# Sums of a graph kernel's edge steps: one report from TensorE for two or four steps in place of one for each

## The edit

`sum_tile` waits for free banks and reports only once per group of steps: a group is two steps in two banks in the softmax loops, four steps in one bank in the filter loop (4 x 128 columns), four steps in two banks in the plain loop (4 x 256 columns). The report adds the number of steps in the group, so the semaphore's count at a group's end is what it was. VectorE before an add, and GpSimd before a gather, wait for the end of the step's group. The softmax loops keep four banks (two groups), the filter loop has three banks (three groups, 12 steps), the plain loop six banks (three groups, 12 steps). The last group ends with the last real step.

```diff
@@ -746,7 +746,7 @@
                                 cutoff_part(2)
 
 
-        def gather_batches(pool, table, width, rows, gathered, summed_tile, picks_read=None):
+        def gather_batches(pool, table, width, rows, gathered, summed_tile, sums, picks_read=None):
 
 
             def gather(n, u):
@@ -755,7 +755,7 @@
                 for q in range(G):
                     if not is_step(n, q):
                         continue
-                    pool.wait_ge(summed_tile, summed(n - RING, q))
+                    pool.wait_ge(summed_tile, sums.done(n - RING, q))
                     at = src_idx[:, n * G + q:n * G + q + 1]
                     nc.gpsimd.indirect_dma_start(out=rows[:, u, q, 0:width], out_offset=None, in_=table,
                                                  in_offset=bass.IndirectOffsetOnAxis(ap=at, axis=0)).then_inc(gathered[u], 16)
@@ -807,26 +807,49 @@
 
             return (j + RING) * G + q + 1
 
-        def sum_tile(pe, j, q, onehot, rows, summed_tile, added, width, turn=4):
+        class Sums:
+
+            def __init__(self, width, group, first_bank, count):
+                self.width, self.group, self.first_bank = width, group, first_bank
+                self.in_bank = min(group, 512 // width)
+                self.banks_of_group = group // self.in_bank
+                self.groups = count // self.banks_of_group
+
+            def area(self, t):
+
+                bank = self.first_bank + t // self.group % self.groups * self.banks_of_group + t % self.group // self.in_bank
+                at = t % self.in_bank * self.width
+                return banks[:, bank, at:at + self.width]
+
+            def end(self, t):
+
+                return min(t // self.group * self.group + self.group, REAL)
+
+            def done(self, n, q):
+
+                if n < 0:
+                    return summed(n, q)
+                return RING * G + self.end(n * G + q)
+
+        def sum_tile(pe, j, q, onehot, rows, summed_tile, added, sums):
 
             if not is_step(j, q):
                 return
-            pe.wait_ge(added, j * G + bank_free(q, turn))
-            nc.tensor.matmul(banks[:, 2 + q % turn, 0:width], onehot, rows, start=True, stop=True).then_inc(summed_tile, 1)
-
-        def bank_free(q, turn):
-
-            before = q - turn if q >= turn else max(e for e in range(G) if e % turn == q) - G
-            return before + 5
-
-        def add_tile(dve, j, q, block, summed_tile, added, width, turn=4):
+            t = j * G + q
+            if t % sums.group == 0:
+                pe.wait_ge(added, max(0, t - (sums.groups - 1) * sums.group) + 4)
+            ins = nc.tensor.matmul(sums.area(t), onehot, rows, start=True, stop=True)
+            if t + 1 == sums.end(t):
+                ins.then_inc(summed_tile, t % sums.group + 1)
+
+        def add_tile(dve, j, q, block, summed_tile, added, sums):
 
             if not is_step(j, q):
                 return
-            dve.wait_ge(summed_tile, summed(j, q))
+            dve.wait_ge(summed_tile, sums.done(j, q))
             dve.wait_ge(added, j * G + q + 4)
-            at = acc[:, bass.ds(block, 1), 0:width].squeeze(1)
-            nc.vector.tensor_tensor(at, at, banks[:, 2 + q % turn, 0:width], ALU.add).then_inc(added, 1)
+            at = acc[:, bass.ds(block, 1), 0:sums.width].squeeze(1)
+            nc.vector.tensor_tensor(at, at, sums.area(j * G + q), ALU.add).then_inc(added, 1)
 
         def softmax_edges(tag, table, row_w, sum_w, heads, node_work=None):
 
@@ -838,6 +861,7 @@
             slope = ATT0_SLOPE if many else ATT2_SLOPE
             GH = G * heads
             ring_w = max(row_w, sum_w)
+            tile_sums = Sums(sum_w, 2, 2, 4)
             st = ExitStack()
             with st:
                 rows = edge_rows if many else sb(st, f"{tag}_rows", [P, RING, G, ring_w])
@@ -887,7 +911,7 @@
                 with nc.Block() as blk:
                     @blk.gpsimd
                     def _(pool):
-                        gather_batches(pool, table, row_w, rows, gathered, summed_tile, cutoff_picked if many else None)
+                        gather_batches(pool, table, row_w, rows, gathered, summed_tile, tile_sums, cutoff_picked if many else None)
 
                     @blk.sync
                     def _(sp):
@@ -975,7 +999,7 @@
                                 nc.scalar.activation(weight[:, u, :], power[:, 0, :], ACT.Exp).then_inc(exp_ready, 1)
                                 act.wait_ge(hot_ready, n + 1)
                                 act.wait_ge(exp_ready, n + 1)
-                                act.wait_ge(summed_tile, summed(n - 2, G - 1))
+                                act.wait_ge(summed_tile, tile_sums.done(n - 2, G - 1))
                                 for q in range(G):
                                     nc.scalar.activation(weighted_hot[:, u % 2, q, :], hot[:, u, q, :], ACT.Copy, scale=weight[:, u, q:q + 1]).then_inc(weighted, 1)
 
@@ -1092,7 +1116,7 @@
                             else:
                                 pe.wait_ge(weighted, j * G + q + 1)
                                 by = weighted_hot[:, u % 2, q, :]
-                            sum_tile(pe, j, q, by, rows[:, u, q, 0:sum_w], summed_tile, added, sum_w)
+                            sum_tile(pe, j, q, by, rows[:, u, q, 0:sum_w], summed_tile, added, tile_sums)
 
                         def pick_cutoff():
                             for h in range(2):
@@ -1333,7 +1357,7 @@
                                 b, b_last = blocks[G], blocks[G + 1]
 
                             def add(q):
-                                add_tile(dve, j, q, blocks[q], summed_tile, added, sum_w)
+                                add_tile(dve, j, q, blocks[q], summed_tile, added, tile_sums)
 
                             rescale(j, blocks[0])
                             add(0)
@@ -1434,7 +1458,7 @@
                          "attn_ready", "we_attn_psum", "we_attn_ready"))
 
                     by_bank = ((0, 0, 3, 0), (1, 3, 6, 0), (0, 6, 7, 3), (1, 7, 8, 3))
-                sum_banks = 3 if filtered else 4
+                tile_sums = Sums(width, 4, 2, 3) if filtered else Sums(width, 4, 0, 6)
                 columns = banks[:, 5, 0:P] if filtered else banks[:, 6, 0:P]
                 we_attn = banks[:, 5, P:P + EDGE_DIM]
                 node = node_work(st, logit_part) if filtered else node_work(st)
@@ -1442,7 +1466,7 @@
                 with nc.Block() as blk:
                     @blk.gpsimd
                     def _(pool):
-                        gather_batches(pool, table, width, rows, gathered, summed_tile)
+                        gather_batches(pool, table, width, rows, gathered, summed_tile, tile_sums)
 
                     if not filtered:
                         @blk.sync
@@ -1578,7 +1602,7 @@
                                 else:
                                     pe.wait_ge(gathered[u], arrived(j, u))
                                 pe.wait_ge(hot_ready, j + 1)
-                            sum_tile(pe, j, q, hot[:, u % 2, q, :], rows[:, u, q, :], summed_tile, added, width, sum_banks)
+                            sum_tile(pe, j, q, hot[:, u % 2, q, :], rows[:, u, q, :], summed_tile, added, tile_sums)
 
                         if filtered:
                             turn_scaled(0, 0)
@@ -1680,7 +1704,7 @@
                             b = blocks[G]
 
                             def add(q):
-                                add_tile(dve, j, q, blocks[q], summed_tile, added, width, sum_banks)
+                                add_tile(dve, j, q, blocks[q], summed_tile, added, tile_sums)
 
                             if filtered and inside(j + 2):
                                 logit_products(j + 2, u2)
```

## What the kernel has to compute

```python
# layers 0 and 2 (softmax): weights are a softmax over the edges of one destination
e = jnp.exp(alpha - m[dst]);  denom = segment_sum(e, dst);  attn = segment_sum(Vh[src] * (e / denom[dst]), dst)
# layer 1 (filter): the weight of an edge is a 128-vector made from its attributes
agg = segment_sum(h[src] * (edge_attr * C[:, None]), dst)
# layer 3 (plain): the product with both degrees' roots, taken out of the sum by the kernel
agg = segment_sum(xw[src] * norm[:, None], dst)
```

## Baseline

| | |
|---|---|
| time, median of 3 runs | 4828.72 us (4824.78 to 4830.54) |
| profiled execution: its time, its span | 4832.31 us, 4830.5 us |
| busy, share of the span: TensorE matmul / VectorE / GpSimd / ScalarE | 73% / 70% / 66% / 42% |
| 120 to 1260 us (first softmax loop): TensorE / VectorE / GpSimd busy | 900.46 / 1014.41 / 820.19 us |
| 1580 to 2350 us (filter loop): the same | 533.25 / 558.33 / 546.13 us |
| 2350 to 3600 us (end of the filter loop, second softmax loop) | 954.20 / 926.54 / 921.45 us |
| 3700 to 4830 us (plain loop) | 660.38 / 541.92 / 813.70 us |
| waits of the `e_rows` gathers at the loops' starts (on instructions of TensorE's queue, L1542 and L1044) | 289.2 + 32.5 us, 3 times |

### Its profile

The page is one execution under the profiler, slowest core; times in us unless marked ns, Lnnn a source line. Parts: engine busy times, 40 slices in busy tenths (PEclk is TensorE's granted clock), DMA queues, the critical chain, the costliest instruction groups (busy, mean ns, idle before and its releaser), DMA issues. The chain is left out here.

```text
span 4830.5 us, 67869 instructions
## 1 busy us (share of the span) xinstructions
PE 3521.0 (73%) x13714; PEld 2529.0 (52%) x13714; DVE 3361.3 (70%) x9601; ACT 2019.0 (42%) x5849; POOL 3206.9 (66%) x3425
## 2 busy tenths in 40 slices
PE   8887777778798766676766588888888555555555
PEld 5555555555654555555555355555555444444444
DVE  7799989999833677777777477777777444444444
ACT  2466666666543433333333466666666000000000
POOL 1477777777200377777777577777777577777776
PEclk9877887777899788888888677777777677777777
DMA  3244444544300444444443234444444233333333
GB/s 117 89 138 139 137 137 139 139 140 138 91 16 3 117 124 125 127 126 125 125 125 108 80 110 114 113 113 114 114 114 110 80 111 112 111 112 112 112 112 101
DMA packets 345411, 539.66 MB, mean 112 GB/s; under 512 B 75656, under 2 KB 237483, under 8 KB 345035
## 3 DMA queue, kind: packets, MB, share of 16 engines
q0 software_dynamic: 146080, 385.23, 28.7%
q1 hardware_dynamic: 191467, 142.70, 10.4%
q10 hardware_dynamic: 7488, 7.72, 0.5%
HBM read 505.27 MB, written 30.07 MB: 111 GB/s over the span
## 5 line engine op out<-in xcount | busy, mean ns | idle before, releaser
L760 POOL DMA_INDIRECT e_rows<-table,src_idx x2490 | 2357.0, 947 | 1079.7 <-issue 529.0
L829 DVE TENSOR_TENSOR acc<-acc,banks 128x273 f32 (+3 forms) x3320 | 1294.9, 390 | 806.7 <-PE banks L815 630.5
L815 PE MATMUL banks<-e_rows,e_hot 128*128 128x128 f32 (+1 forms) x3320 | 989.6, 441 | 703.4 <-DMA e_rows<-table,src_idx 440.7
L815 PEld LDWEIGHTS banks<-e_rows,e_hot 128*128 128x128 f32 x3320 | 754.2, 257 | 931.4 <-DMA e_rows<-table,src_idx 482.8
L760 POOL DMA_INDIRECT edge_rows<-table,src_idx x830 | 799.7, 964 | 255.5 <-issue 186.5
L815 PE MATMUL banks<-edge_rows,e_hot 128*128 128x273 f32 x1660 | 696.5, 549 | 18.9 <-DVE edge_rows L1277 17.5
L815 PE MATMUL banks<-e_rows,e_weighted_hot 128*128 128x257 f32 x1660 | 652.9, 527 | 13.5 <-ACT e_weighted_hot L980 12.9
L944 ACT ACTIVATE e_apart<-const,dst_loc 128x128 bf16<-128x128 f32 x1664 | 505.9, 389 | 16.1 <-PEq L538 9.1
L815 PEld LDWEIGHTS banks<-e_rows,e_weighted_hot 128*128 128x128 f32 x1660 | 372.0, 253 | 107.2 <-issue 28.5
L815 PEld LDWEIGHTS banks<-edge_rows,e_hot 128*128 128x128 f32 x1660 | 370.4, 254 | 101.2 <-DVE edge_rows L1277 23.1
L980 ACT ACTIVATE e_weighted_hot<-e_hot,e_weight 128x128 f32<-128x128 f32 x832 | 254.4, 388 | 9.8 <-issue 1.1
(11 more groups left out here) (314 smaller groups left out, 4946.9 us busy)
## 6 DMA issues: line engine op xcount, KB each, us to landing
e_edge_in<-in_edge_attr SPq DMA_DIRECT2D x830, 80.0 KB
e_rows<-table,src_idx POOLq DMA_INDIRECT x2490
e_node_rows<-node_line SPq DMA_DIRECT2D x104, 256.0 KB, 3.5
edge_rows<-table,src_idx POOLq DMA_INDIRECT x830
table<-n_row SPq DMA_DIRECT2D x49, 132.0 KB, 1.7
table<-fn_row ACTq DMA_DIRECT2D x49, 129.0 KB
X<-in_x SPq DMA_DIRECT2D x1, 6272.0 KB
values<-table SPq DMA_DIRECT2D x49, 128.0 KB, 2.0
```

What stands on the lines that cost most here:

```text
L760: nc.gpsimd.indirect_dma_start(out=rows[:, u, q, 0:width], out_offset=None, in_=table, in_offset=bass.IndirectOffsetOnAxis(ap=at, axis=0)) ...
L815: nc.tensor.matmul(banks[:, 2 + q % turn, 0:width], onehot, rows, start=True, stop=True).then_inc(summed_tile, 1)
L829: nc.vector.tensor_tensor(at, at, banks[:, 2 + q % turn, 0:width], ALU.add).then_inc(added, 1)
```

## Measured

New time over old: 1.019, so slower.

The kernel with the change takes 4920.29 us (median of 8 runs, 4916.36 to 4922.46), 4828.35 us before in the same comparison: the ratio is 1.019, with a 95% interval of 1.0179 to 1.0201. The change costs 92 us. The prediction was 4833 us, with 4826 to 4848 us as its range.

The account below looks back on a forecast made before the run. The prediction took GpSimd's chain of gathers, about 4170 us, to bound all four loops and stay untouched; removed TensorE waits and reports lay beside it, and delays at the loops' ends added 4 us: 4833 us, range 4826 to 4848.

Parts of the forecast that it names:

- the gathers' chain: All four loops: GpSimd's gathers, one behind another, bound the kernel; about 4170 us of the span.
- GpSimd's even beat: All four loops: a gather takes 947 ns, 964 in the first softmax loop, with about 0.305 us between two.
- the change touches none of it: All loops: same gathers behind the same waits, counts up to three steps later in a 32-step ring; 4170 us unchanged.
- a pair is often complete before VectorE reaches it: First softmax loop: the reason given for holding the slower case, 4853 us, less likely.
- the right rival: First softmax loop: held adds slow VectorE, 4853 us with the drains; slower by over 0.2% had chance 0.22.
- the rival's own sum: First softmax loop: adds lose 0.5 us per batch, 0.29 spare, so 0.2 us x 104 not absorbed; 4853 us with drains.
- It was given 0.6 us: Second softmax loop: delay added at its end, about 0.6 us, as at each softmax loop's end.
- the drains: Loop ends: added delay, about 1.4 us plain, perhaps as much filter, about 0.6 each softmax; sum +4 us.

## Review

### Why the prediction was wrong

The time went from 4828.35 to 4920.29 us, 70.1 us of it in the first softmax loop, because there VectorE's adds, held until the second step of a pair is summed, made VectorE slower than the gathers that had set the pace. The prediction had said that the change leaves the gathers' chain alone.

**Right: the gathers set the pace before.** The prediction read GpSimd's even beat, 947 or 964 ns and 0.305 us between, as the bound of all four loops. In the filter and plain loops this held with the change too: TensorE's stalls on banks in the filter loop (202.2 us between 1800 and 2600 us before) vanished with twelve steps of room, and the filter loop took 1070.8 us for 1069.3. With the pairs of the softmax loops undone and the groups of four kept the kernel took 4827.09 us, against 4826.97 before.

The Trainium skill, "Perfetto Trace Analysis", section "Per-instruction lifecycle", says that the end of a DMA issued by GpSimd is the end of its descriptor generation. By that the transfer of the rows does not stand in the 947 ns. The trace agrees so far as the length of the row hardly shows: the median gather took 945 ns in the filter loop, with 128 floats per row, and 947 ns in the plain loop, with 256.

**Wrong: that the change touches none of it.** This is the step that failed: "the change touches none of" the gathers' 4170 us. The prediction took a bound that it had read before the change as one that stays. A gather also needs a free place in the ring, and that comes only if VectorE keeps up. With the pairs VectorE does not: in the first softmax loop its adds wait 1.29 us per batch of eight steps for the second step of the pair, the batch takes 10.81 us in place of the gathers' 10.15, the ring fills, and GpSimd waits up to 1.5 us for it. That costs 54 us in the gathers and 15 us in the drain, since the loop ends with a fuller ring. Most of the 92 us, 70.1 by the profiles, lie in this loop, and its cause is shown from two sides: in the kernel before, holding only the adds of steps 2 and 4 of that loop until the next step is summed makes 4900.65 us out of 4834.40, while pairs in which every step is reported and added at once, with TensorE's and GpSimd's waits still by pairs, take 4828.13 us, against 4826.97.

**Wrong: "a pair is often complete before VectorE reaches it."** The prediction had named the right rival, the held adds in the first loop at 4853 us, and put it aside with this sentence. It had not gone through TensorE's order. Between steps 2 and 3 TensorE turns the maxima, which waits for VectorE, and between 4 and 5 it does five score products; so the second step is seldom done when VectorE comes: its adds waited 137 times in 74 batches, 22 times in 79 before. With the same pairs, but that work moved out of them, the first loop with the dense stage behind it took 1446.9 us in place of 1505.3, and the kernel 4869.97 us against 4834.40 before.

**Wrong in size: the rival's own sum.** It had 0.5 us lost per batch, 0.29 us to spare, and 4853 us. Measured are 1.29 us lost and 0.65 us to spare. The wait for new rows, 0.29 us a batch, is only the part of the spare time that the list of waits shows at one place. With one held add in the kernel before, VectorE waited 0.77 us per batch, and the kernel took 4838.50 us, 11.5 us more; with two it waited 1.29 us, and the kernel took 66 us more. The loss has a threshold. VectorE's own work is 9.5 us in a batch and the gathers' beat 10.15, so (9.5 + 0.77 - 10.15) x 104 batches = 12 us for one held add and (9.5 + 1.29 - 10.15) x 104 = 67 us for two, near what was measured. The waits are read from the same traces, so this accounts for the loss and does not forecast it. It is not exact either: with the other work moved out of the pairs the wait was 0.65 us, which by this sum costs nothing, and the first loop's stage was still 11.7 us longer than before (there the own work came to 9.59 us).

**Missed: the second softmax loop.** It was given 0.6 us and lost 18.8, of which 14.1 lie behind its last gather. Single profiles say that two parts work together: held adds alone, with TensorE waiting for each bank, left the loop at 1084.3 us against 1080.0 before, the two-bank wait alone at 1077.8, both at 1098.8, and at 1100.9 in the kernel where TensorE's other work was moved out of the first loop's pairs. Between 2700 and 3740 us TensorE's summing matmuls waited 31.9 us for VectorE's adds with the change, 0.5 us before, and 34.8 us with the two-bank wait alone, where it cost nothing. The full kernels point the same way, 4901.91 us without the two-bank wait and 4920.29 with it, but their intervals overlap (1.015 to 1.0186 and 1.0179 to 1.0201) and part of the difference lies in the first loop. How the delay is passed on in this loop stays open.

**Missed, small: the drains.** The filter loop was to lose about 1.4 us at its end, and the wait behind its last gather grew from 32.47 to 34.25 us, so that term was near. The plain loop was to lose 1.4 us at its end and gained as much. The forecast delay was there: VectorE's last add ended 3.03 us behind TensorE's last matmul, in place of 0.57. But TensorE's last six steps took 2.86 us in place of 5.39, at another clock (below), and began 2.0 us behind the last gather in place of 3.6.

### What to carry to other kernels

A report for several steps delays the consumer's work on the first of them by all that the producer does before the last, its other work in the queue included. So walk through the producer's order between the steps of a group, and look above all for an instruction there that waits for the consumer. And a bound read from a profile holds only as far as the next engine's spare time: work that out for the batch (period less its own work), and compare it with the delay. Here a delay of 0.77 us against 0.65 us to spare cost 11.5 us in 104 batches, and one of 1.29 us cost 66 us: little near the threshold, and nearly all of the excess above it in every batch. Where the reports lay beside the bound, as in the filter and plain loops, fewer of them brought nothing (4827.09 us, against 4826.97).

### What the runs showed of the hardware

- A report of TensorE that adds 4 to a semaphore in place of 1 made no gather longer (their mean over the `e_rows` loops stayed 947 ns), and in the filter and plain loops 208 reports in a loop in place of 830 gave no time back: these loops stayed within 1.5 us.
- The last six steps of the plain loop, 12 matmuls, took 5.39 us before and 2.86 us after. The granted clock was 0.50 between 4819 and 4822 us before, which is 1.2 GHz, and 1.00 between 4908 and 4911 us after, which is 2.4 GHz. TensorE had idled 3.85 us ahead of them before and 0.97 us after, where the batch before ran 6.67 us without a break:

```profile
4900.76 6.67 PE L841 MATMUL banks<-e_rows,e_hot 128*128 128x256 f32 x16 [3.01 <-DMA e_rows<-table,src_idx]
...
4908.40 2.86 PE L841 MATMUL banks<-e_rows,e_hot 128*128 128x256 f32 x12 [0.97 <-DMA e_rows<-table,src_idx]
```

The Trainium skill, "TensorE: Matmul & The Clock Gate", section "What's actually happening", says that the clock has these two states and follows how busy the engine has been of late. The two traces agree: 0.50 behind the longer idle stretch, 1.00 behind the shorter one and the longer run. It is one batch in either trace, and no median rests on it.
